# Four gated layers: later weights loaded from the local stage on, idle products placed in the crosses' score phases

## The diff under test

Of `w`, the load during the first cross takes only the next cross's six weights; the rest is loaded on a semaphore of its own, from a point in the second layer of the local stage. Of the local stage's weights that load takes only the first layer's; SyncE issues the second layer's at the start of the local stage. In the crosses the places W2 and W3 move behind the first product of the score phases S0 and S4, their counts grow, and they write to another bank.

```diff
-W_KEYS, W_FIRST = 4 * P, 10 * P
+W_KEYS, W_FIRST, W_NEXT = 4 * P, 10 * P, 16 * P
...
 def load_rest(g, sp):
...
-    sp.dma_start(g.w[:, W_FIRST:], a["w"][:, W_FIRST:]).then_inc(g.rest_loaded, 16)
+    sp.dma_start(g.w[:, W_FIRST:W_NEXT], a["w"][:, W_FIRST:W_NEXT]).then_inc(g.rest_loaded, 16)
...
-    for d in range(WEIGHT_SLOTS):
-        for part in ("qkv", "wo", "ffn"):
-            load_part(g, t, d, part, sp)
+    for part in ("qkv", "wo", "ffn"):
+        load_part(g, t, 0, part, sp)
+
+
+def load_later(g, sp):
+
+    sp.dma_start(g.w[:, W_NEXT:], g.a["w"][:, W_NEXT:]).then_inc(g.later_loaded, 16)
...
     def tensor(self, pe):
         g, l = self.g, self.l
         pe.wait_ge(g.rest_loaded, REST_LOADS)
+        if l > 1:
+            pe.wait_ge(g.later_loaded, 16)
...
-CROSS_ORDER = ("W0 R0:0 R1:1 R2:2 R3:3 W4 R4:4 R5:5 | W1 R6:0 T0 R7:1 R8:2 W2 S0:3 S1:4 S2:5 S3:0 R9:1 | T1 R10:2 R11:3 W3 R12:1 | "
-               "S4:4 S5:5 S6:2 S7:0 R13:3 | T2 R14:1 R15:4 | U0 U1 U2 U3 S8:3 S9:5 S10:2 S11:1 T3 V0 V1 V2 V3 U4 "
+CROSS_ORDER = ("W0 R0:0 R1:1 R2:2 R3:3 W4 R4:4 R5:5 | W1 R6:0 T0 R7:1 R8:2 S0:3 W2 S1:4 S2:5 S3:0 R9:1 | T1 R10:2 R11:3 | R12:1 | "
+               "S4:4 W3 S5:5 S6:2 S7:0 R13:3 | T2 R14:1 R15:4 | U0 U1 U2 U3 S8:3 S9:5 S10:2 S11:1 T3 V0 V1 V2 V3 U4 "
...
-WARM_TIMES = {0: (3, 2, 2, 2), 1: (7, 4, 1, 1), 2: (0, 2, 2, 2), 3: (0, 1, 1, 1), 4: (0, 2, 7, 6)}
+WARM_TIMES = {0: (3, 2, 2, 2), 1: (7, 4, 1, 1), 2: (3, 3, 4, 4), 3: (3, 2, 3, 3), 4: (0, 2, 7, 6)}
...
-                    "W": lambda n: keep_warm(g, pe, WARM_TIMES[n][l], TURN_BANK if n in (0, 1, 4) else VALUES_BANK)}
+                    "W": lambda n: keep_warm(g, pe, WARM_TIMES[n][l], TURN_BANK)}
...
             def reload_qkv(u, given):
                 reload("qkv", u, v_filled, GROUPS * (u + 1))
+                if u == TILES:
+                    load_later(g, sp)
...
+            for d in range(1, WEIGHT_SLOTS):
+                for part in ("qkv", "wo", "ffn"):
+                    load_part(g, t, d, part, sp)
             run((gather, reload_qkv, reload_wo, reload_ffn))
```

More of the change, by code:

```diff
@@ L1617, in gated_layers @@
         g.part_loaded = {part: [g.sem(f"{part}_loaded{i}") for i in range(WEIGHT_SLOTS)] for part in ("qkv", "wo", "ffn")}
+        g.later_loaded = g.sem("later_loaded")
         g.gates_prepared, stored = g.sem("gates_prepared"), g.sem("stored")
@@ L1662, in _ @@
                 sp.wait_ge(g.rest_loaded, REST_LOADS)
+                sp.wait_ge(g.later_loaded, 16)
 def lay_out(inputs):
```

## The computation

```python
x = x + tanh(g_xattn[0]) * _L0_xattn_ref(_layernorm(x), ctx, ...)   # cross with rotary positions
x = x + tanh(g_ffn[0])   * _L0_ffn_ref(_layernorm(x), ...)          # the local stage: 6 layers
x = x + tanh(g_xattn[1]) * _L1_xattn_ref(_layernorm(x), ctx, ctx, mask, ...)
x = x + tanh(g_ffn[1])   * _L1_ffn_ref(_layernorm(x), ...)          # 2 of 8 experts
x = x + tanh(g_xattn[2]) * _L2_xattn_ref(_layernorm(x), ctx, mask, ...)
x = x + tanh(g_ffn[2])   * _L2_ffn_ref(_layernorm(x), ...)          # 8 soft experts
x = x + tanh(g_xattn[3]) * _L3_xattn_ref(_layernorm(x), ctx, ctx, ...)
x = x + tanh(g_ffn[3])   * _L3_ffn_ref(_layernorm(x), ...)          # quantised product

# a cross, in short
scores = einsum('bhqd,bhkd->bhqk', q, k)     # 16 heads, 256 x 256 each
out = softmax(scores) @ v @ Wo

# the local stage, in short: 6 layers of windowed attention (16 heads of 64) and a gated feed-forward
for i in range(6):
    x = attn_layer(shift_tokens(x), Wqkv[i], ..., Wo[i]) + x
    x = ffn_layer(shift_tokens(x), ...) + x
```

## The kernel as it stood

| | |
|---|---|
| time, median of 3 runs | 485.67 us (483.09 to 493.9) |
| profiled execution's own time | 488.49 us |
| its span | 486.7 us (slowest of 8 cores; 479.2 to 486.7) |
| granted TensorE clock by core | 0.959 (the slowest core) to 0.977 |
| TensorE products, weight loads | 442.6 us (91%), 309.1 us (64%) |
| VectorE, ScalarE, GpSimd | 301.0 us (62%), 292.6 us (60%), 206.8 us (42%) |
| moved by DMA | 26.77 MB |

### Its profile

One profiled execution on the slowest core, in us unless ns is written; L12 is line 12 of the kernel. 1 busy time (PEld: TensorE's weight loads), 2 busy tenths in 40 slices (PEclk: granted clock), 3 DMA queues, 4 the chain that ended last, 5 costly groups with the idle time before them and its releaser, 6 DMA issues. The chain is left out here.

```text
span 486.7 us, 12457 instructions; the slowest of 8 cores (479.2 to 486.7 us)
## 1 busy us (share of the span) xinstructions
PE 442.6 (91%) x4640; PEld 309.1 (64%) x4640; DVE 301.0 (62%) x701; ACT 292.6 (60%) x646; POOL 206.8 (42%) x367
## 2 busy tenths in 40 slices
PE   8897889999999999999999999988799789957984
PEld 3466456867786777767776867775357556743661
DVE  1771679578857875786689578851363537254843
ACT  2635257878786877777786868784333354635531
POOL 1010288768858794978578657840000000000000
PEclk9959999999999999999999999999899896798998
DMA  6898000421041114122212000000000000000000
GB/s 155 273 284 272 3 0 22 136 60 54 23 154 45 52 34 142 45 60 82 85 47 70 23 3 1 27 20 2 0 1 3 1 0 1 3 0 2 1 3 11
DMA packets 9227, 26.77 MB, mean 55 GB/s; under 512 B 1872, under 2 KB 5712, under 8 KB 8272
## 3 DMA queue, kind: packets, MB, share of 16 engines
q1 hardware_dynamic: 8592, 25.02, 16.9%
q10 hardware_dynamic: 576, 0.96, 0.8%
HBM read 22.69 MB, written 0.13 MB: 47 GB/s over the span
## 5 line engine op out<-in xcount | busy, mean ns | idle before, releaser
L1510 POOL TENSOR_TENSOR scratch<-scratch,l_rs 128x512 f32<-128x512 f32 x48 | 49.9, 1040 | 38.2 <-DVE l_rs L1554 38.2
L1487 POOL TENSOR_TENSOR scratch<-scratch 128x512 f32<-128x512 f32 x48 | 61.0, 1270 | 1.6 <-DVE scratch L1528 1.6
L1261 PE MATMUL banks<-l_wa,l_y 128*128 128x512 f32 x96 | 52.4, 627 | 3.8 <-ACT scratch L1408 1.3
L754 POOL TENSOR_SCALAR x<-x,gbo 128x256 f32<-128x256 f32 x2 | 1.8, 924 | 118.0 <-DVE gbo L797 118.0
L1505 POOL TENSOR_TENSOR scratch<-scratch,l_rn 128x512 f32<-128x512 f32 x48 | 50.0, 1042 | 3.8 <-POOL l_rn L1499 0.2
L148 PE MATMUL banks<-warm 128*128 128x512 bf16 x160 | 46.3, 415 | 3.2 <-PEq L333 1.3
L762 DVE TENSOR_REDUCE x_mrow<-banks 128x2 f32<-128x512 f32 x64 | 40.7, 686 | 13.2 <-PE banks L632 12.9
L743 ACT ACTIVATE scratch<-banks 128x512 f32<-128x512 f32 x48 | 24.8, 605 | 29.9 <-PE banks L650 16.8
L1549 DVE TENSOR_REDUCE l_ps<-scratch 128x4 f32<-128x512 f32 x48 | 32.8, 684 | 15.3 <-ACT scratch L1434 14.5
L1536 DVE TENSOR_REDUCE l_sums<-scratch 128x8 f32<-128x512 f32 x48 | 32.9, 685 | 12.4 <-ACT scratch L1408 12.0
L1525 DVE TENSOR_TENSOR scratch<-banks,l_tab 128x512 f32<-128x512 f32 x48 | 33.0, 688 | 9.3 <-PE banks L1261 7.5
(11 more groups left out here) (215 smaller groups left out, 984.5 us busy)
## 6 DMA issues: line engine op xcount, KB each, us to landing
l_wa<-in_wa SPq DMA_DIRECT2D x6, 1536.0 KB, 7.8
l_wf<-in_wf SPq DMA_DIRECT2D x6, 580.5 KB, 4.3
l_wa<-in_wa SPq DMA_DIRECT2D x6, 512.0 KB, 4.0
w<-in_w SPq DMA_DIRECT2D x1, 2752.0 KB, 13.5
l_vm<-scratch SPq DMA_DIRECT2D x24, 96.0 KB, 2.1
l_qkscale<-in_qkscale SPq DMA_DIRECT2D x1, 768.0 KB, 16.9
l_vm<-scratch SPq DMA_DIRECT2D x24, 32.0 KB, 2.2
cf<-in_cf ACTq DMA_DIRECT2D x1, 448.0 KB, 10.0
```

Source lines behind the costliest of these rows:

```text
L1261: pe.matmul(qk_bank, t.y[:, tile * P:(tile + 1) * P], weights(d)[:, n * BANK:(n + 1) * BANK], start=True, stop=True).then_inc(projected, 1)
L1487: pool.tensor_tensor(qk, ta, tb, ALU.add).then_inc(rotated, 1)
L1510: pool.tensor_tensor(p, p, t.rs[:, N % 2, :].unsqueeze(2).broadcast_to([P, 4, P]), ALU.mult).then_inc(p_normed, 1)
```

## A guess before measuring

TensorE was taken to set the pace in the crosses, VectorE's maxima limiting the clock gain. 485.7 - 2.6 - 1.3 - 2.5 - 2.5 + 2 = 478.8 us, 8 in 10 between 473 and 484.

## On the chip

The edit cost 2.7% of the run time.

The changed kernel takes 498.74 us (median of 4 runs, 496.81 to 504.52) against 485.73 us before: 1.0273 times the time of before, 95% interval 1.0208 to 1.0338. It is 2.7% slower. The ratios, and the means over cores further down, leave out the slow runs (one die disturbed, or over 1.5% above the kernel's fastest run); the medians have all runs. The profiled execution took 496.81 us with a span of 495.0 us on its slowest core, core 2.

What follows compares the result with a forecast made beforehand.

Steps and rivals of the forecast that it cites:

- the gain of 5 us: First and third cross: sixteen more idle products hold TensorE's clock, -2.5 us in each.
- The standstill of 2.6 us: First cross, during the load traffic: TensorE's 2.63 us stop with no named releaser was expected to go, -2.6 us.
- 1.3 us of half clock: First cross, behind the standstill (0.57 in 48 to 51 us): the half clock was expected to go with it, -1.3 us.
- the 3.9 forecast: First cross: the standstill's -2.6 us and the following half clock's -1.3 us taken together.
- the fetch of instructions that was argued: First cross: the standstill was taken for an instruction fetch behind the weights, expected to go, -2.6 us.
- The idle products give back 2.5 us in the first cross and 2.5 in the third.: Half clock there could give back 4.5 us each; VectorE's maxima and cores losing the clock limit it to 2.5 each.
- The products cost 0.24 us each, and about half of the 3.9 us lies on the path.: All four crosses: sixteen added idle products, 3.9 us in all, about half on the path, +2 us.
- +2 us: All four crosses: the share of the added idle products' 3.9 us taken to lie on the path.
- The way to a slower time.: Crosses: clock stays low, standstill moves, products paid at up to double, about 491 us; slower by over 2% got 0.05.

## Review

### Why the prediction was wrong

The prediction was 478.8 us, slightly faster than before; measured were 498.74, 2.7% slower. The failed step is the gain of 5 us that the added idle products were to bring by holding the clock: they cost time and lengthened the half clock.

**The main cause.** The change moved idle products (products of zeros whose results nobody reads) from waits into the score phases, behind the first of four items that use different quarters of TensorE's rows and run at the same time. An idle product uses all rows and parts them: at half clock one item alone takes 1.96 us and the other three 2.10, where all four together take 2.11. Two results show that the place is the cause. With the new counts put back at the old places (none of them in the first cross, and in the old bank) and the deferred loads kept, the kernel took 482.15 us: the whole loss of 13 us is gone, and more. And with all of the changed kernel's idle products moved only from behind the first item to behind the fourth, in the changed kernel's bank, it took 493.46 us. The mean core (the mean span of all eight) gained 11.8 us and its half clock, the time at a granted clock of 0.50, fell from 36.4 to 17.4 us. So the parting makes most of the loss of the mean core, and 5.3 us in the time of the slowest by the medians. Only 3.4 of the 11.8 us are paid at full clock; the rest goes with the half clock. What remains of the loss is idle products that are paid on TensorE's path and not in a wait, 7.1 us at full clock in the four crosses together.

That products in separate quarters of the rows overlap is what the Trainium skill states in TensorE: Matmul & The Clock Gate, section "Part 3: Packing small matmuls — row/col tiling", with a measured 3.07 times for four of them of 512 columns. The traces agree: four items in 2.11 us against 1.96 for one. By the Trainium skill, TensorEngine Tiling (Array Packing), section "Key Properties", a change between such modes drains the engine; the traces show the parted rounds, and no run tells a drain from the mere order of the products.

**"The standstill of 2.6 us goes, and 1.3 us of half clock with it."** The standstill went, the size in the end did not hold. With the deferred loads alone no core shows the standstill, which was 2.08 to 3.63 us on seven of eight cores, and the first cross became 3.4 us shorter in the mean of the cores, near the 3.9 forecast. But the time fell only from 485.7 to 484.3 us, which is within the noise (ratio 0.9941 to 1.0006): in the execution that was profiled, four cores instead of two took 34.5 us for the third cross, and the slowest core sets the time. What the standstill was stays open. With the new order alone (504.72 us) and the weights in flight past 48 us, as before, no core stood still there for over 1.35 us, so that the weights in flight are not enough to make it. In the 2.63 us of the slowest core before, one packet of the instruction queue (0.02 MB) moved among 185 of data, which fits the fetch of instructions that was argued; it does not show it.

**"The idle products give back 2.5 us in the first cross and 2.5 in the third."** This is the step that failed in sign. The half clock of a core grew from 24.3 to 36.4 us, and the third cross went from 29.8–34.5 us over the cores to 33.5–39.3. The idea that more idle products hold the clock was not wrong as such: with the deferred loads and the products in waits, the half clock was 28.1 us with none there, 23.1 with the old counts and 14.1 with the new ones. Behind the first item they bring it up. One thin product of 128 columns there, in place of all of them, gave 48.7 us of half clock a core and 497.92 us; no product there gave 28.1 and 487.35. Some of this is the parted phase itself, which is longer and runs at half clock; what in it keeps the clock down is open.

**"The products cost 0.24 us each, and about half of the 3.9 us lies on the path."** The price of one was right at full clock (four take 1.04 us; at half clock 1.89) and the cost of its place was missed: in place of +2 us, the idle products cost 7.1 us at full clock behind the four items, and the parting 3.4 more. The trace of before would have shown the danger: 16 score records pass in 1.19 us in the fourth cross, though in the mean each lasts 480 ns. Whoever sees that must ask what a product between them does. Also missed was that the move takes the older idle products, two and one to a place in the last three crosses, out of gaps where they were all but free: the kernel without any there takes 35.3, 29.6 and 28.5 us at full clock for these crosses, with them in the waits and the same loads 35.5, 29.8 and 28.5.

**The way to a slower time.** It was put as a clock that stays low, products paid at half clock, a standstill that moves elsewhere: about 491 us. The first two came true, the standstill did not move, and the parting, which was not in it, brought the time to 498.74 us.

### What to carry to other kernels

Idle products that are to hold TensorE's clock belong in its waits, ahead of a group of products that use separate parts of the rows, and not within such a group: 482.15 us against 498.74 here. Whether a product that uses one quarter of the rows could stand within it was not measured. To see whether products overlap, compare the time of one record with the time in which the whole group passes; where it overlaps, the order within it is as much a part of the cost as the number of products. And where the slowest of eight cores sets the time and the clock falls at other places on each, read the mean core and the half clock of all cores beside the time, or a real gain is lost from sight.

### What the runs showed of the hardware

One full-row product of 128 columns, 0.29 us long, between the first and the second of four quarter-row items nearly doubles the time of the four at half clock (1.96 + 2.10 us for 2.11). Eight of these in the kernel cost the mean core 14.6 us (493.1 against 478.5). By an estimate at most 10.3 of that is the price of 20.6 us more at half clock, at half a microsecond each; the rest is the longer phases' own time.

A core that spends 13.7 us of the third cross at half clock needs 34.5 us for what takes 29.8 at full clock. Which cores do so is not fixed by the code of that cross: two of eight before and four with only the loads deferred, in one execution of each. With four and three idle products in its waits none of the eight did, in one execution.
